# A Mamba mixer with a routed expert layer: the router's last step taken earlier in the drain, the chunk counts moved into the mixer's block, and the first expert pair placed in front of three shared tiles

**Profile.** One profiled execution on the slowest core, in us unless ns is written; L12 is line 12 of the kernel. 1 busy time (PEld: TensorE's weight loads), 2 busy tenths in 40 slices (PEclk: granted clock), 3 DMA queues, 4 the chain that ended last, 5 costly groups with the idle time before them and its releaser, 6 DMA issues. The chain is left out here.

```text
span 1307.8 us, 27653 instructions
## 1 busy us (share of the span) xinstructions
PE 1184.2 (91%) x8420; PEld 1060.6 (81%) x8420; DVE 944.2 (72%) x3217; ACT 911.6 (70%) x2015; POOL 928.8 (71%) x1153
## 2 busy tenths in 40 slices
PE   5899999999999999999999998399998999998960
PEld 4788888888888888888888886299988989898960
DVE  6888889899899899899899896444434443443874
ACT  5689889889889889889889886234534344443553
POOL 2687887777777777777777777257666666673586
PEclk8999999999999999999999998599999999999985
DMA  8400100111111110110110101357676767665575
GB/s 283 147 17 21 55 30 30 48 35 30 48 34 30 48 34 30 49 34 30 49 33 30 36 26 33 88 161 183 170 172 151 179 159 168 172 152 118 162 228 166
DMA packets 114743, 119.91 MB, mean 92 GB/s; under 512 B 20928, under 2 KB 100864, under 8 KB 114688
## 3 DMA queue, kind: packets, MB, share of 16 engines
q1 hardware_dynamic: 100352, 96.16, 23.2%
q0 software_dynamic: 14336, 23.08, 9.6%
HBM read 70.63 MB, written 48.56 MB: 91 GB/s over the span
## 5 line engine op out<-in xcount | busy, mean ns | idle before, releaser
L1131 POOL TENSOR_TENSOR mamba_arena<-mamba_arena 128x512 f32<-128x512 f32 (+2 forms) x384 | 379.5, 999 | 152.5 <-DVE mamba_arena L833 121.5
L833 DVE TENSOR_TENSOR mamba_arena<-bank,mamba_arena 128x512 f32<-128x512 f32 (+2 forms) x352 | 168.0, 489 | 34.7 <-POOL mamba_arena L1131 14.8
L439 PE MATMUL bank<-identity,mamba_arena 128*128 128x128 f32 x704 | 110.3, 276 | 13.0 <-ACT mamba_arena L664 8.6
L1516 PE MATMUL bank<-xt_hi,wsgu_hi 128*128 128x256 f32 x384 | 114.7, 299 | 8.0 <-DVE xt_lo L1892 2.7
L439 PEld LDWEIGHTS bank<-identity,mamba_arena 128*128 128x128 f32 x704 | 86.0, 145 | 33.9 <-issue 21.0
L1516 PE MATMUL bank<-xt_lo,wsgu_hi 128*128 128x256 f32 x384 | 110.0, 287 | 0.0
L1516 PE MATMUL bank<-xt_hi,wsgu_lo 128*128 128x256 f32 x384 | 110.0, 286 | 0.0
L660 ACT ACTIVATE mamba_arena<-bank 128x512 f32<-128x512 f32 x192 | 100.1, 538 | 8.2 <-PE bank L439 5.8
L833 DVE TENSOR_TENSOR mamba_arena<-bank_s,mamba_arena 128x1024 f32<-128x1024 f32 x64 | 78.4, 1225 | 6.9 <-ACT bank_s L674 2.8
L1516 PEld LDWEIGHTS bank<-xt_hi,wsgu_hi 128*128 128x128 f32 x384 | 74.5, 194 | 10.3 <-DVE xt_lo L1892 3.8
L664 ACT ACTIVATE mamba_arena<-x_all,mamba_arena 128x256 f32 (+1 forms) x128 | 69.4, 594 | 11.5 <-DVE mamba_arena L833 11.5
(11 more groups left out here) (389 smaller groups left out, 4356.5 us busy)
## 6 DMA issues: line engine op xcount, KB each, us to landing
experts_arena<-in_egu SPq DMA_DIRECT2D x64, 256.0 KB, 3.8
routed_sum<-zeros SPq DMA_DIRECT2D x1, 8320.0 KB, 29.1
x_all<-in_x SPq DMA_DIRECT2D x32, 256.0 KB, 2.7
token_table<-mamba_arena SPq DMA_DIRECT2D x64, 128.0 KB
normed_transposed<-mamba_arena SPq DMA_DIRECT2D x32, 256.0 KB, 2.0
experts_arena<-normed_transposed SPq DMA_DIRECT2D x32, 256.0 KB, 3.7
experts_arena<-in_edown SPq DMA_DIRECT2D x64, 128.0 KB, 2.7
experts_arena<-routed_sum SPq DMA_DIRECT2D x32, 256.0 KB, 3.7
```

The source lines that it names most:

```text
L439: return nc.tensor.transpose(out, in_, identity[:, :])
L833: return nc.vector.tensor_tensor(out, a, b, op)
L1131: return nc.gpsimd.tensor_tensor(out, a, b, op)
L1516: last = nc.tensor.matmul(out[:, f * 256:(f + 1) * 256], w[:, k, columns], x[:, k, :], start=n == 0, stop=n == len(parts) - 1)
```

**Starting point.**

| what | value |
|---|---|
| median of 3 runs | 1310.48 us (1307.86 to 1313.88) |
| the profiled execution, its own time | 1309.56 us |
| its span in the profile | 1307.8 us |
| granted TensorE clock, mean | 0.964 of full speed |
| PE / DVE / ACT / POOL busy | 91% / 72% / 70% / 71% |
| PE busy, 820 to 830, 830 to 840, 840 to 850 us | 4.53, 1.58, 3.94 us of 10 |
| PE busy, 870 to 880 us | 10.00 us of 10 |

**Task.**

```python
# x: (2, 4096, 256); 64 experts, top 8, capacity 128 slots an expert
x = x + layernorm(mamba2(layernorm(x)))          # in-projection, conv of 4 taps, scan, gated norm, out-projection
h = layernorm(x)
gu = h @ shared_gate_up_w                        # shared expert, 512 wide
shared = silu(gu[:, :512]) * gu[:, 512:] @ shared_down_w * sigmoid(h @ shared_gate_w)
w, idx = top_k(softmax(h @ gate_w), 8); w = w / w.sum()
pos = cumsum(onehot(idx)) - 1                    # place of a token in its expert's buffer, over all tokens
buf[idx, min(pos, 128)] = h                      # only pos < 128 counts
out = (silu(buf @ Wg) * (buf @ Wu)) @ Wd         # 64 experts, 128 wide
x = x + layernorm(sum_k(w * out[idx, pos]) + shared)
```

**Modification.** In the drain, VectorE takes the statistics of the last step ahead of the weights of an older one, TensorE transposes the last normalised step before the count matmul of the step before, the last count stands ahead of the last weights, and GpSimd keeps an older count later. The joining and comparing of counts and the chunk matmuls go from the second block to the end of the mixer's block, into buffers of the mixer that are free by then, and the comparison is cut in three pieces (14, 12 and 6 steps) where there were two. In iteration 0 of the experts the three m_ tiles' up-projections are left out; they are issued in iteration 1, behind the first pair's up- and around its down-projection. In the mixer's first iteration the masks are made earlier, and the two memsets stand before the loop.

```diff
@@ mixer, TensorE
+                    if is_number(i) and i == STEPS + 2:
+                        eng.wait_ge(x2_normed, STEPS)
...
+                                last = transpose(bank[3][:, (k * NB + b) * P:(k * NB + b + 1) * P], x2_norm[:, b, k * P:(k + 1) * P])
+                        last.then_inc(x2_turned, 1)
                     if real(j4):
                         if is_number(j4) and real(j4):
                             eng.wait_ge(chosen_ready, j4 + 1)
...
+                eng.wait_ge(carry_steps, CARRY_MATRIX)
+                nc.tensor.matmul(carry_bank, carry_from, count_now[:, :], start=True, stop=True).then_inc(carry_counted, 1)
+                nc.tensor.matmul(spread_bank, ones[0:NE, :], carry_spread[0:NE, :], start=True, stop=True)
+                for n, chunks in enumerate(PIECES):
+                    eng.wait_ge(carry_steps, ENDS_COMPARED + n)
+                    for i in range(chunks.start, chunks.stop):
+                        last = nc.tensor.matmul(chunk_bank, ends_before[:, i, :], fold, start=i == 0, stop=i == STEPS - 1)
+                last.then_inc(carry_counted, 1)
@@ mixer, VectorE
+                nc.vector.memset(state, 0.0)
+                nc.vector.memset(count_now[:, :], 0.0)
...
+                    if is_number(i) and i == 0:
+                        eng.wait_ge(s_kinds, 7)
+                        eng.nop(nofuse=True)
+                        for b in range(NB):
...
+                            nc.vector.tensor_scalar(run_fixed[rows, b], ...).then_inc(s_kinds, 1)
+                            nc.vector.tensor_scalar(run_moving[rows, b], ...).then_inc(s_kinds, 1)
...
+                    if is_number(i) and i == STEPS + 1:
+                        eng.wait_ge(x2_ready, j2 + 1)
...
+                            last = nc.vector.bn_stats(st_2[:, b, :], x_now[:, b, :])
...
+                    if is_number(i) and i == STEPS + 3:
...
+                        nc.vector.tensor_scalar(counts[:, :], bank[1][:, 0:P], count_now[:, :], None, ALU.add).then_inc(counts_ready, 1)
                     if real(j4):
                         eng.wait_ge(picked_ready, j4 + 1)
                         nc.vector.tensor_reduce(top_sum, picked, AX.X, ALU.add).then_inc(top_sum_ready, 1)
...
+                eng.wait_ge(carry_steps, LAST_COUNT)
+                eng.nop(nofuse=True)
+                nc.vector.tensor_scalar(carry_spread[0:NE, :], identity[0:NE, 0:NE], count_now[0:NE, :], None, ALU.mult).then_inc(carry_steps, 1)
+                eng.wait_ge(carry_counted, CARRY_MOVED)
+                nc.vector.tensor_copy(carry, carry_bank).then_inc(carry_steps, 1)
...
+                nc.vector.tensor_scalar(ends[:, :], ends[:, :], carry, None, ALU.add).then_inc(carry_steps, 1)
+                eng.wait_ge(carry_steps, ENDS_KEPT)
+                for chunks in PIECES:
+                    n = chunks.stop - chunks.start
+                    nc.vector.tensor_tensor(ends_before[:, chunks, :], ends[:, chunks].unsqueeze(2).broadcast_to([P, n, P]),
+                                            past_slot.unsqueeze(1).broadcast_to([P, n, P]), ALU.is_lt
+                                            ).then_inc(carry_steps, 1)
+                eng.wait_ge(carry_counted, CHUNKS_COUNTED)
@@ experts, TensorE (ScalarE and VectorE likewise)
+                    if is_number(i) and i == 1:
+                        eng.wait_ge(wgu_loaded01, 16 * j1 + 16)
...
+                        last.then_inc(up_e_done0, 1)
+                    if is_number(i) and i == 1:
+                        eng.wait_ge(m_xt_split, d + 1)
...
+                        up_shared(bank[6], 0, 1).then_inc(m_up_done0, 1)
+                    if is_number(i) and i == 1:
+                        eng.wait_ge(wdown_loaded00, 16 * j1 + 16)
...
+                        last.then_inc(down_e_done0, 1)
+                    if is_number(i) and i == 1:
+                        up_shared(bank[7], 1, 1).then_inc(m_up_done1, 1)
+                    if is_number(i) and i == 1:
+                        eng.wait_ge(act_split0, j1 + 1)
                         down_shared(bank[0], 0, 0)
+                    if is_number(i) and i == 1:
+                        eng.wait_ge(m_act_ready0, d + 1)
+                        up_shared(bank[6], 2, 1).then_inc(m_up_done2, 1)
...
-                    if not odd and real(d, 8):
+                    if not odd and real(d, 8) and not (is_number(i) and i == 0):
                         eng.wait_ge(m_xt_split, d + 1)
...
                         up_shared(bank[6], 0, 1).then_inc(m_up_done0, 1)
```

More of the change, by code:

```diff
@@ L643, in iteration @@
                         nc.tensor.matmul(bank[4][:, :], xbc[:, 5, 0, :], flat(state[:, 0]), start=True, stop=True).then_inc(read_done0, 1)
-                    if real(j3):
+                    if real(j3) and not (is_number(i) and i == STEPS + 2):
                         if real(j3 + 3):
@@ L864, in iteration @@
                         eng.nop(nofuse=True)
-                        nc.vector.tensor_copy(count_now[:, :], counts[:, P - 1:P])
+                        last = nc.vector.tensor_copy(count_now[:, :], counts[:, P - 1:P])
+                        if is_number(j5) and j5 == STEPS - 1:
+                            last.then_inc(carry_steps, 1)
                     if real(j1):
@@ L1096, in iteration @@
                         tt(state[:, 1], bank[4][:, :].rearrange("p (h d) -> p h d", h=NH), state[:, 1], ALU.add).then_inc(state_ready1, 1)
+                    if is_number(i) and i == STEPS + 1:
+                        eng.wait_ge(x2_ready, j2 + 1)
+                        x_now = of_step(x_all, j2)
+                        for b in range(NB):
+                            last = nc.vector.bn_stats(st_2[:, b, :], x_now[:, b, :])
+                        last.then_inc(x2_stats, 1)
+                    if is_number(i) and i == STEPS + 1:
+                        eng.wait_ge(x2_stats, j2 + 1)
+                        eng.nop(nofuse=True)
+                        for b in range(NB):
+                            last = nc.vector.bn_aggr(mv_2[:, b, :], st_2[:, b, :])
+                        last.then_inc(x2_mean, 1)
+                    if is_number(i) and i == STEPS + 3:
+                        if is_number(j4) and real(j4):
+                            eng.wait_ge(counts_done, j4 + 1)
+                        if real(j4 - 1):
+                            eng.wait_ge(counts_stored, 32 * j4)
+                            eng.wait_ge(end_kept, j4)
+                        nc.vector.tensor_scalar(counts[:, :], bank[1][:, 0:P], count_now[:, :], None, ALU.add).then_inc(counts_ready, 1)
                     if real(j4):
@@ L1102, in iteration @@
                         nc.vector.reciprocal(top_inv, top_sum).then_inc(top_inverse, 1)
-                    if real(j2):
+                    if real(j2) and not (is_number(i) and i == STEPS + 1):
                         eng.wait_ge(x2_ready, j2 + 1)
@@ L1118, in iteration @@
                         tt(xdt[:, 0], x_tok[:, 0], per_head(sp["dt"][:, 0, :]), ALU.mult).then_inc(xdt_ready0, 1)
-                    if real(j4):
+                    if real(j4) and not (is_number(i) and i == STEPS + 3):
                         if is_number(j4) and real(j4):
@@ L1171, in iteration @@
                         tt(rs_2, ve_2, minus_half[:, :], ALU.pow).then_inc(x2_scale, 1)
+                    if is_number(i) and i == STEPS + 2:
+                        eng.wait_ge(counts_ready, j5 + 1)
+                        eng.nop(nofuse=True)
+                        nc.gpsimd.tensor_copy(ends[:, bass.ds(j5, 1)], counts[:, P - 1:P]).then_inc(end_kept, 1)
                     if real(j1):
@@ L1268, in build @@
         shared = view(NB, STEPS // 2, DM)
[L1270 to L1275, removed]
+        late = shared[:, 1, 0, NE:2 * NE]
         chunk_of = view(NE)
@@ L1418, in iteration_r1 @@
                         eng.dma_start(xt[:, 1].rearrange("p k t -> p (k t)"), xnt_d[bass.ds(d + 16, 1), :, :].rearrange("o p f -> (o p) f")).then_inc(m_xt_loaded, 16)
-                    if real(j1, 16):
+                    if real(j1, 16) and not (is_number(i) and i == 1):
                         if real(j1 - 1, 16):
@@ L1557, in iteration_r1 @@
                         last.then_inc(rows_turned1, 1)
-                    if real(j1, 16):
+                    if is_number(i) and i == 1:
+                        eng.wait_ge(m_xt_split, d + 1)
+                        if real(d - 1, 8):
+                            eng.wait_ge(m_shared_ready, d)
+                        up_shared(bank[6], 0, 1).then_inc(m_up_done0, 1)
+                    if is_number(i) and i == 1:
+                        eng.wait_ge(wdown_loaded00, 16 * j1 + 16)
+                        eng.wait_ge(wdown_loaded01, 16 * j1 + 16)
+                        eng.wait_ge(act_e_ready0, j1 + 1)
+                        for m in range(2):
```

(81 more changed lines are left out.)

214 lines of the change are left out of this document (138 added, 76 removed).

**Outcome.** New time over old: 1.0043, so close to no change.

The changed kernel takes 1315.66 us (median of 20 runs, 1308.35 to 1319.66); the kernel before, run beside it 20 times, 1308.25 us (1305.17 to 1315.03). The ratio is 1.0043, 95% interval 1.0027 to 1.0059: slower by 0.43%, where faster by 0.65% had been forecast. The traced execution of the changed kernel took 1309.01 us, close to its shortest, so the trace shows where time comes from and goes to, and only the ratios show what it is worth.

A forecast was written before the change was run, and what follows sets the result against it. Behind the three changed places the kernel was taken as bound by unchanged work, so its earlier start counts: prologue 2 + seam 7 - first pair 1 = 8 us off 1310.48, forecast 1302 us, range 1296 to 1308.

The forecast's parts named there:

- The seam gives 7 us: Between mixer and experts: first gather starts near 840 instead of 847.24 us, 7 us, the drain's gain included.
- The drain: Last router steps at the mixer's end: taking step 31 first brings the last count 3 us earlier.
- The chunk counts: Counts moved into the mixer's block: overlap the last stores and, with the drain, end near 837 us.
- The prologue gives 2 us: Before step 0's convolution: masks fall into VectorE's idle time, memsets before the first load lands; 2 us gained.
- The first pair loses 1 us: First expert pair: second pair's tokens come some 4 us later, GpSimd's queue hides most; 1 us lost.
- The rival named in the prediction: Experts: shared tiles hold second pair's tokens on VectorE, seam's 7 us given back, about 1311 us; within 0.5%: 0.34.

**Why the prediction was wrong.**

The main cause of the slowdown is the first pair's place: the first expert pair's work now stands in front of three shared tiles. With drain and counts changed alone the kernel took 0.9975 of the time before (medians 1309.37 and 1311.57 us); with the first pair moved as well, on the same chip, 1.0019 (median 1315.54 us). So on top of drain and counts the move costs 0.44%, 5.8 us, more than the seam gains. The traces say the same: from GpSimd's first gather to its last scatter the experts take 351.7 to 352.0 us in the three traces with the first pair in its old place, and 357.1 to 358.5 us in the three of the change with and without its prologue part. Made alone on the kernel before, the move cost 0.13% (0.9995 to 1.003), which is not clear of noise; there TensorE kept its full clock and the first token rows were asked for 2.2 us sooner behind the first gather than before, though its trace too shows 4.3 us more from first gather to last scatter.

- "The seam gives 7 us" (drain shorter, counts overlapped with the last stores). Mechanism right, size too large. The first gather started 5.4 us earlier, 1.5 of them from the prologue, so about 4 (4.0 in the trace without the prologue part); in time drain and counts alone gave 0.25%, 3.3 us. Two terms were mis-sized. The drain was put at 3 us and gave 1.5 of its own. The chunk counts did end near 837 us as forecast (837.52), but now they end the mixer's block: the next block began at 838.62 us, where it had begun at 838.30, so the boundary itself did not move; behind it the gather still waited 2.77 us for the table's store and started at 841.88. With the prologue's 2 us and the seam's 7 it should have started 9 us earlier; it started 5.4 us earlier.
- "The prologue gives 2 us". VectorE's convolution began 3.4 us earlier, and 1.5 us of it reached the end of the mixer in the first trace. In the times it is not to be seen: with the first pair as before, ratio 0.998 with the new prologue and 0.9975 with the old, on two chips. The nine traces suggest why. Five of them have a half-clock stretch between 44 and 57 us, two of the four with the old prologue and three of the five with the new. GpSimd's last residual addition of the mixer comes 1.2 to 1.5 us earlier with the new prologue where there is no such stretch (817.17 and 817.34 against 818.58 and 818.67 us), and 0.8 to 1.8 us later where there is one (821.94 to 822.76 against 820.93 and 821.15 us).
- "The first pair loses 1 us" is the step that failed. It looked at VectorE and GpSimd: the second iteration's tokens would come later, and GpSimd's queue would hide most of it. TensorE was left out. In the kernel before two up-projections of shared tiles (the m_ tiles) ran while it waited for the first rows, and cost nothing, since 0.75 us of wait was left behind them; the third ran for the most part in the next wait, 0.90 us for ScalarE. Moved behind the rows all three run where TensorE is busy without a gap, and the waits stay empty. From the first rows' transposes to the second pair's up-projection TensorE took 15.9 us with the first pair moved and 9.7 without. With the wait filled by work that is thrown away, and the clock at full, it took 13.2 us: in this stretch about 3.5 us are the tiles moved out of the waits, and the rest, up to 2.7 us, is the clock. The first part seems enough for a loss: with the wait filled the kernel took 1.0017 of the time before (1.0002 to 1.0031), against 0.998 (0.9955 to 1.0004) for the same drain, counts and prologue on the same chip with the first pair in its old place. How much of the clock's part reaches the end of the kernel is not shown.
- That clock: behind a wait of 2.95 us for rows, four transposes and 0.90 us for ScalarE the first pair's up-projection ran at 1.2 GHz and took 3.75 us, where it took 1.95 us at 2.4 GHz when the tiles left 0.75 us of the wait. The Trainium skill (TensorE: Matmul & The Clock Gate, "HAM oscillation — how this bites in real kernels") says that a wait for DMA between short groups of matmuls can put the array back to the throttled clock. The trace agrees on the fall, 3.75 against 1.95 us, though the group ahead of this wait was not short (843.88 to 852.17 us).
- The rival named in the prediction, that VectorE holds the second iteration's tokens behind the three tiles and GpSimd never makes it up, was nearest in outcome, with about 1311 us and no gain, but it named the wrong engine and no loss beyond the seam's gain. With the token numbers made ahead of those tiles' operations, GpSimd's wait of 4.32 us was gone, and the kernel still took 1316.56 us, ratio 1.0028 (1.001 to 1.0046).

What stays open: the change as a whole has 1.0043 (1.0027 to 1.0059), and the same without its prologue part 1.0019 (1.0002 to 1.0036). The intervals overlap. Whether the prologue adds to the loss in the presence of the moved pair, for instance by the half-clock stretch in the mixer, or the chips differ, was not settled; the two kernels were not run side by side. So of the 0.43% the moved pair explains what turns the seam's gain into a loss of 0.19%, and the rest is open.

**What to carry to other kernels.**

Work that fills a wait for a DMA cost nothing there; moved into a stretch where its engine is busy without a gap it cost most of its length (3.5 us for three tiles of about 1.4 us each), and the wait that it left empty cost the clock as well in the next group. Before work is put in front of other work, look on the engine that executes both at what it does in the wait and behind it, not only at the engines downstream. A serial stage taken across a block boundary can become the end of the block that it goes into, and then gains less than its length: here drain and counts together moved the first gather by 4 us, not by 7.

**What the runs showed of the hardware.**

How much of the first pair ran at the low clock went with TensorE's wait for the first rows, in the six traces that have the first pair's work ahead of the m_ tiles. In all of them the transposes and some 0.90 us of waiting for ScalarE stand between that wait and the first up-projection. Behind waits of 0.41 and 1.17 us the up-projection took 2.02 us, behind 2.62 us 3.46, behind 2.95 and 4.09 us 3.75, and behind 3.92 us 3.76. Behind the two longest waits the transposes were slow too, 1.09 us instead of 0.63.

Executions differ in where TensorE falls to the low clock, also those whose mixers are the same. In four of the nine traces (the kernel before, both of the changed kernel, and the change without its prologue part) the clock stayed at 1.00 from 44 to 56 us; in the other five it fell there, behind a wait for VectorE of 2.42 to 2.45 us that all nine have. One of the five is the change with its first-pair order taken back, which took 1309.55 us in the traced execution:

```profile
44.00:48.00 4.00, 2.77 (x14) 2.81 (x14) 3.69 (x18) 2.60 (x8) 0.26 (x1) 0.63 0.24 77
48.00:52.00 4.00, 4.00 (x19) 4.00 (x19) 1.50 (x5) 1.07 (x2) 1.27 (x1) 0.50 0.24 68
52.00:56.00 4.00, 4.00 (x11) 2.69 (x11) 4.00 (x11) 3.86 (x9) 2.07 (x2) 0.59 0.24 66
```

Its first gather was 4.8 us later than in the changed kernel's first trace (846.64 against 841.88 us), though the mixers of the two kernels are the same. Of the changed kernel's 20 runs the six longest, from 1317.46 us on, have a mean granted clock of 0.956 to 0.959, the six shortest, up to 1312.93 us, 0.961 to 0.963. A difference of 5 us between two single executions of this kernel therefore says little by itself.
